# Local attention scores and dots in 64-wide tiles of TensorE, with output rows of two segments joined before the transpose

**Profiler page.** One profiled execution on the slowest core, in us unless ns is written; L12 is line 12 of the kernel. 1 busy time (PEld: TensorE's weight loads), 2 busy tenths in 40 slices (PEclk: granted clock), 3 DMA queues, 4 the chain that ended last, 5 costly groups with the idle time before them and its releaser, 6 DMA issues. The chain is left out here.

```text
span 1483.6 us, 23873 instructions
## 1 busy us (share of the span) xinstructions
PE 1236.1 (83%) x8724; PEld 1005.1 (68%) x8724; DVE 799.4 (54%) x2154; ACT 592.2 (40%) x1560; POOL 425.8 (29%) x460
## 2 busy tenths in 40 slices
PE   5976562559999999999999999999999873996454
PEld 4543231448888988988988988898898752653222
DVE  6731114446676676676676676676676425741111
ACT  3111111434555555555555555555555411201111
POOL 0212221023334334334334324324324300022222
PEclk9996775889999999999999999999999986998766
DMA  9639984100000000000000000000000106828994
GB/s 278 186 115 287 252 194 102 55 13 2 16 1 19 19 1 19 19 1 19 19 1 19 19 1 19 19 2 19 19 1 5 61 4 194 216 89 215 257 261 92
DMA packets 98905, 116.15 MB, mean 78 GB/s; under 512 B 5600, under 2 KB 94704, under 8 KB 98544
## 3 DMA queue, kind: packets, MB, share of 16 engines
q1 hardware_dynamic: 89968, 93.76, 24.8%
q0 software_dynamic: 8832, 21.01, 5.3%
HBM read 98.99 MB, written 15.76 MB: 77 GB/s over the span
## 5 line engine op out<-in xcount | busy, mean ns | idle before, releaser
L779 POOL TENSOR_TENSOR addend<-vraw,nb_head 128x1024 f32<-128x1024 f32 x64 | 152.8, 2387 | 538.3 <-ACT vraw L1042 538.3
L1056 ACT COPY mem<-bank 128x258 f32<-128x258 f32 x240 | 90.2, 376 | 355.3 <-PE bank L928 340.5
L928 PEld LDWEIGHTS bank<-outs,pad 128*128 128x128 f32 x960 | 129.4, 192 | 63.8 <-issue 33.7
L796 POOL TENSOR_TENSOR pad<-neg_sk,own_half 128x256 f32<-128x256 f32 x240 | 145.0, 612 | 94.1 <-PE bank L928 87.8
L928 PE MATMUL bank<-outs,pad 128*128 128x129 f32 x960 | 159.2, 288 | 15.1 <-DVE outs L1218 12.4
L916 PE MATMUL bank<-mem,sg_kq 128*128 128x129 f32 x1024 | 163.5, 282 | 2.9 <-ACT mem L1056 2.9
L1218 DVE SCALAR_TENSOR_TENSOR outs<-bank,rden,addend 128x128 f32<-128x128 f32 x512 | 156.5, 347 | 9.0
L916 PEld LDWEIGHTS bank<-mem,sg_kq 128*128 128x128 f32 x1024 | 139.6, 193 | 21.3 <-ACT mem L1056 18.3
L946 PE MATMUL bank<-wo,x_sb 128*128 128x256 f32 x512 | 145.7, 392 | 2.1 <-ACT x_sb L1063 1.2
L867 PE MATMUL bank<-wv,xnT 128*128 128x128 f32 x1024 | 135.0, 275 | 4.8 <-DVE addend L1200 4.8
L1211 DVE RECIPROCAL rden<-bank 128x2 f32<-128x2 f32 x256 | 43.8, 171 | 168.7 <-PE bank L916 164.9
(11 more groups left out here) (154 smaller groups left out, 2331.7 us busy)
## 6 DMA issues: line engine op xcount, KB each, us to landing
wg<-in_w_gate SPq DMA_DIRECT2D x32, 704.0 KB, 10.1
wu<-in_w_up SPq DMA_DIRECT2D x32, 704.0 KB, 11.9
wd<-in_w_down SPq DMA_DIRECT2D x32, 384.0 KB, 12.5
wd<-in_w_down SPq DMA_DIRECT2D x32, 320.0 KB, 13.8
dispatch_table<-xw POOLq DMA_DIRECT2D x2, 2560.0 KB, 11.1
x_sb<-in_x SPq DMA_DIRECT2D x4, 512.0 KB, 5.9
tok_row<-slot_tokens POOLq DMA_DIRECT2D x2, 1024.0 KB, 5.8
ffn_sum<-x_sb POOLq DMA_DIRECT2D x4, 512.0 KB, 3.5
```

The costliest lines, as they stand in the source:

```text
L779: nc.gpsimd.tensor_tensor(addend[r][:, t0:t0 + 4, :, :], vraw[:, :, :].unsqueeze(2).broadcast_to([P, 4, 2, DV]), nb_head[r][:, :].unsqueez ...
L796: nc.gpsimd.tensor_tensor(pad[s % PADS][:, :, :], neg_sk[r][:, s // 2:NT:NT // 2, :], own_half[:, s % 2:s % 2 + 1].unsqueeze(2).broadcast_ ...
L928: mm = nc.tensor.matmul(bank[4][:, b * BM:b * BM + MV], pad[s % PADS][:, b, :], outs[s % 2][:, b, :], start=(s == 0 and b == 0), stop=True ...
L1056: nc.scalar.copy(mem[:, :, :], bank[4][:, :].rearrange("p (b c) -> p b c", c=BM)[:, :, 0:MV]).then_inc(mem_ready, 1)
```

**Starting point.**

| what | value |
|---|---|
| median of 3 runs | 1482.72 us |
| profiled execution | 1485.4 us, span 1483.6 us |
| TensorE matmul (PE) busy, whole span | 1236.1 us (83%) |
| PE busy, 550 to 750 us | 200.00 of 200.00 us, granted clock 1.00 |
| VectorE, ScalarE, GpSimd busy, 550 to 750 us | 137.31, 111.94, 72.04 us |
| blocks in 350 to 1150 us (copies of `probT`, L1052) | 58 of 64 |
| idle of weight loads (PEld) before `update` L928, 350 to 1150 us | 45.1 us |

**Computes.**

```python
def step(carry, seg):                      # lax.scan over 16 segments
    mem, z = carry
    qq, kk, vv = seg                       # [batch 2, head 16, 64, 128]
    sigma_q = elu(qq) + 1.0
    scores = where(causal_mask, einsum('bhsk,bhtk->bhst', qq, kk) / scale, -inf)   # 64 x 64
    att_dot = softmax(scores) @ vv
    att_mem = sigma_q @ mem / (sigma_q @ z)
    sigma_k = elu(kk) + 1.0
    delta = vv - sigma_k @ mem / (sigma_k @ z)
    mem_new = mem + einsum('bhsk,bhsv->bhkv', sigma_k, delta)
    z_new = z + sigma_k.sum(-2)
    att = beta * att_mem + (1.0 - beta) * att_dot
    return (mem_new, z_new), att.reshape(B, 64, H * 128) @ Wo
```

**Change tried.** Scores of the two segments of a tile are computed alone, as calls of 64 x 64 on column tiles of TensorE, and two tiles share one square of 128 x 128, so mask, maximum, exponential, copy and transpose work on half the columns. The dots become eight calls with 64 x 64 weights in the four quadrants of the array, into two banks. GpSimd copies the query rows of every odd segment into the free half of the even segment's buffer (`merge_rows`; four buffers in place of two), and one transpose serves two segments; its copy out of PSUM (`copy_attT`) is spread over two segments. `update` waits for each batch entry's rows by itself, and the output projection's calls stand at other places.

```diff
-                outs = [sb(scope, f"outs{i}", [P, B, MV]) for i in range(2)]
+                outs = [sb(scope, f"outs{i}", [P, B, MV]) for i in range(4)]
...
+                    def merge_rows(h, s):
+
+                        pool.wait_ge(mem_psum, NUP * h + s)
+                        pool.wait_ge(out_ready, 2 * NSEG * h + (2 * s + 2))
+                        nc.gpsimd.tensor_copy(outs[(s - 1) % 4][0:SEG, :, 0:DV], outs[s % 4][0:SEG, :, 0:DV]).then_inc(rows_merged, 1)
...
+                            if bl:
+                                merge_rows(h, s - 1)
+                            elif not first:
+                                merge_rows(h - 1, NSEG - 1)
...
+                            merge_rows(h, s + 1)
...
-                            for t in range(4):
-                                mm = nc.tensor.matmul(bank[0][:, t * P:(t + 1) * P], qraw[:, t, :], kraw[:, t, :], start=True, stop=True)
+                            for j in range(2):
+                                for g in range(2):
+                                    sc = slice(g * SEG, (g + 1) * SEG)
+                                    for m in range(2):
+                                        mm = nc.tensor.matmul(bank[0][m * SEG:(m + 1) * SEG, (2 * j + g) * SEG:(2 * j + g + 1) * SEG],
+                                                              qraw[:, 2 * j + m, sc], kraw[:, 2 * j + m, sc], start=True, stop=True,
+                                                              tile_position=(0, m * SEG))
                             mm.then_inc(s_psum, 1)
 
                         def probsT():
                             pe.wait_ge(p_ready, 16 * h + (4 * bl + 4))
-                            for t in range(4):
-                                mm = nc.tensor.transpose(bank[0][:, t * P:(t + 1) * P], prob[:, t, :], ident)
+                            for j in range(2):
+                                mm = nc.tensor.transpose(bank[0][:, j * P:(j + 1) * P], prob[:, j, :], ident)
                             mm.then_inc(pt_psum, 1)
 
                         def dots():
                             pe.wait_ge(pt_ready, 4 * h + (bl + 1))
                             pe.wait_ge(v_rest, 4 * h + (bl + 1))
                             pe.wait_ge(v_raw, 4 * h + (bl + 1))
-                            for t in range(4):
-                                mm = nc.tensor.matmul(bank[2][:, t * P:(t + 1) * P], probT[:, t, :], vrest[:, t, :], start=True, stop=True)
+                            for j in range(2):
+                                for m in range(2):
+                                    for g in range(2):
+                                        rows = slice(g * SEG, (g + 1) * SEG)
+                                        mm = nc.tensor.matmul(bank[2 + 4 * g][m * SEG:(m + 1) * SEG, j * P:(j + 1) * P],
+                                                              probT[rows, j, m * SEG:(m + 1) * SEG], vrest[rows, 2 * j + m, :],
+                                                              start=True, stop=True, tile_position=(g * SEG, m * SEG))
                             mm.then_inc(dot_psum, 1)
...
+                        elif h:
+                            pe.wait_ge(out_ready, 2 * NSEG * h)
...
-                        if s % 4 == 0:
-                            pe.wait_ge(attT_ready, 4 * h + s // 4)
                         pe.wait_ge(pad_ready, NUP * h + (s + 1))
-                        pe.wait_ge(out_ready, 2 * NSEG * h + (2 * s + 2))
                         for b in range(B):
+                            pe.wait_ge(out_ready, 2 * NSEG * h + (2 * s + 1 + b))
                             mm = nc.tensor.matmul(bank[4][:, b * BM:b * BM + MV], pad[s % PADS][:, b, :],
-                                                  outs[s % 2][:, b, :], start=(s == 0 and b == 0), stop=True, skip_group_check=True)
+                                                  outs[s % 4][:, b, :], start=(s == 0 and b == 0), stop=True, skip_group_check=True)
                         if s == 0:
                             mm = nc.tensor.matmul(bank[4][:, DV:2 * BM:BM], ident, z_init[:, :],
                                                   start=False, stop=True, skip_group_check=True)
                         mm.then_inc(mem_psum, 1)
 
-                    def transpose_out(h, s):
+                    def transpose_out(h, p):
+                        pe.wait_ge(rows_merged, 8 * h + (p + 1))
+                        if p % 2 == 0 and 4 * h + p // 2 > 0:
+                            pe.wait_ge(attT_ready, 8 * h + p)
                         for b in range(B):
-                            mm = nc.tensor.transpose(bank[5 + b][:, (s % 4) * P:(s % 4 + 1) * P],
-                                                     outs[s % 2][:, b, 0:DV], ident)
+                            mm = nc.tensor.transpose(bank[5][:, (2 * b + p % 2) * P:(2 * b + p % 2 + 1) * P],
+                                                     outs[2 * p % 4][:, b, 0:DV], ident)
                         mm.then_inc(attT_psum, 1)
 
                     def project_out(h, r, c):
 
                         if c == 0:
                             pe.wait_ge(wo_loaded, 16)
-                            pe.wait_ge(attT_ready, 4 * h + 4)
+                            pe.wait_ge(attT_ready, 8 * h + 8)
                         mm = nc.tensor.matmul(bank[7][:, 0:D], attT[r][:, c * P:(c + 1) * P], wo[:, c, :], start=(c == 0), stop=(c == ROWG - 1))
                         if c == ROWG - 1:
                             mm.then_inc(wo_psum, 1)
+
+                    WO_AT = ((0, (3, 3)), (2, (1, 1, 2, 3, 3)), (7, (1, 1, 2, 3)), (11, (1, 1, 2, 3, 3)))
...
-                                wo_part = [lambda c=4 * bl + i: project_out(h - 1, n, c) for i in range(4)]
-                                after[1].append(wo_part[0])
-                                before[2].append(wo_part[1])
-                                after[3] += wo_part[2:]
+                                c0, parts = WO_AT[bl]
+                                for sub in parts:
+                                    after[sub].append(lambda c=c0: project_out(h - 1, n, c))
+                                    c0 += 1
...
-                                    transpose_out(h, s)
-                                else:
-                                    pe.wait_ge(out_ready, 2 * NSEG * h + 2 * NSEG)
+                                if s and s % 2 == 0:
+                                    transpose_out(h, s // 2 - 1)
+                                elif s == 0 and not first:
+                                    transpose_out(h - 1, NSEG // 2 - 1)
...
-                                nc.scalar.activation(prob[:, t, :], smask[:, t, :], ACT.Exp, bias=sh[:, t:t + 1], scale=SCALE,
+                                nc.scalar.activation(segs(prob)[:, t, :], segs(smask)[:, t, :], ACT.Exp, bias=sh[:, t:t + 1], scale=SCALE,
                                                      accum_out=rs[:, t:t + 1]).then_inc(p_ready, 1)
...
-                        nc.scalar.copy(probT[:, :, :], bank[0][:, :].rearrange("p (t c) -> p t c", c=P)).then_inc(pt_ready, 1)
+                        nc.scalar.copy(probT[:, 0:2, :], bank[0][:, 0:2 * P].rearrange("p (t c) -> p t c", c=P)).then_inc(pt_ready, 1)
...
-                    def copy_attT(h, r, j):
-                        act.wait_ge(attT_psum, NSEG * h + (4 * j + 4))
-                        dst = attT[r].rearrange("p (c b j m n) -> p j b m n c", b=B, c=ROWG, j=4, m=2)[:, j]
-                        src = psum[:, 5:7, :].rearrange("p b (m x) -> p b m x", m=2)[:, :, :, SEG:SEG + P]
-                        for m in range(2):
-                            mm = nc.scalar.copy(dst[:, :, m, :, :], src[:, :, m, :].rearrange("p b (n c) -> p b n c", c=ROWG))
-                        mm.then_inc(attT_ready, 1)
...
+                    def copy_attT(h, r, j, u):
+                        act.wait_ge(attT_psum, 8 * h + (2 * j + 2))
+                        dst = attT[r].rearrange("p (c b j m u n) -> p j b m u n c", b=B, c=ROWG, j=4, m=2, u=2)[:, j]
+                        src = bank[5].rearrange("p (b m u x) -> p b m u x", b=B, m=2, u=2)
+                        nc.scalar.copy(dst[:, :, :, u, :, :], src[:, :, :, 1 - u, :].rearrange("p b m (n c) -> p b m n c", c=ROWG)
+                                       ).then_inc(attT_ready, 1)
...
+                                    if sub < 3 and bl:
+                                        copy_attT(h, r, bl - 1, sub - 1)
+                                    elif sub < 3 and not first:
+                                        copy_attT(h - 1, 1 - r, 3, sub - 1)
...
-                            nc.vector.tensor_tensor(smask[:, :, :], bank[0][:, :].rearrange("p (t c) -> p t c", c=P),
-                                                    causal.unsqueeze(1).broadcast_to([P, 4, P]), ALU.add).then_inc(s_masked, 1)
```

(60 more changed lines are left out.)

**After the run.** Change in run time: -3.1%.

The changed kernel takes 1437.74 us (median of 4 runs, 1433.6 to 1447.28) against 1484.63 us of the kernel before in the same comparison: a ratio of 0.9689, 95% interval 0.96 to 0.9778. Runs of one kernel differ by 14 to 22 us, much of it outside the attention (in the eight traces of this document, one of each kernel, what lies outside its memory reads takes 592.7 to 605.4 us), so the attention is also measured inside the traces, by the starts of the memory reads. The view of one line gives them (durations in ns, then first and last start in us).

The account below looks back on a forecast made before the run. TensorE, never idle, was taken to bound the attention: 0.23 + 0.47 + 0.96 - 0.5 = 1.15 us a block, cut to 0.85, saves 51 us over 60 blocks; with some 4 us in the last head, 1427 us (1388 to 1465).

Parts of the forecast that it names:

- the premise that TensorE has no idle time: Attention: TensorE is busy 200.00 of 200.00 us, so a shorter list of work shortens the time, 13.8 us a block.
- the scores: Scores in each block: two column tiles with half the columns take half of 0.97 us, 0.48 us saved.
- the allowance: Attention blocks: a quarter taken off the net 1.15 us, for short-filled segments waiting for VectorE or ScalarE, leaving 0.85 us.
- the separate wait of the update: Update in the last head: waiting for each batch entry's rows separately saves some 4 us.
- The transposes: TensorE in each block: probabilities' transposes fall from four to two, 0.23 us; outputs' from eight to four, 0.47 us.
- Tiles side by side: Scores and dots: small calls run together on tiles, as in the feed-forward layer, at 0.03 us a record.
- The change between full array and tiles: TensorE in each block: four changes cost an estimated 0.1 to 0.15 us each, 0.5 us lost.
- The dots: Dots in each block: four quadrants take half of 0.97 us, 0.48 us saved.
- "VectorE ... [has] room for ... the smaller dots": Attention: VectorE, busy 137 us of 200, has room for the joining copies and the smaller dots.

Follow-up runs that it names:

- the full squares: Changed kernel with scores, mask, exponential, transposes of the probabilities and dots put back to full 128 x 128 squares: 1458.07 us, ratio to the kernel before 0.981.

**Why the prediction was right in sum, and where its terms missed.**

The forecast was 1427 us, between 1388 and 1465; the measurement is 1437.74 us. The main cause is the one it named, TensorE's list of work in the attention, but in half of the places only. A block is four segments of a head, and the work of the next head is spread over them: the projection of the queries and the dots go into the first, the projection of the keys into the second, the scores into the third, the rest of the values and the transposes of keys and probabilities into the fourth. In the first and the fourth segment TensorE's list set the pace, and there the change made it shorter. With the time of four transposes put back into the fourth segment, as many as it had lost, and nothing else, that segment took 3.74 us where it holds two calls of the output projection, as it had before the change (3.75; 3.31 in the changed kernel), and the first fifteen of the sixteen heads, from the first read to the last head's first update, took 824.8 us instead of 799.6. That is 25.2 us, of 33.9 that the change brought there.

In the second and the third segment the premise that TensorE has no idle time, and that a shorter list is a shorter time, did not hold even before. The update there came 0.76 us behind the start of the first of VectorE's two rows, its results for the two batch entries (the mean of 56 blocks, in both segments; the least is also 0.76), right behind the second row, though TensorE showed 200.00 of 200.00 us busy. The timeline of the kernel before has both:

```profile
700.24 0.61 DVE L1218 SCALAR_TENSOR_TENSOR outs<-bank,rden,addend 128x128 f32<-128x128 f32 x2
700.62 0.40 PE L846 MATMUL bank<-xnT_hi,wqk_lo 128*128 128x512 f32 x1
701.00 0.68 PE L928 MATMUL bank<-outs,pad 128*128 128x129 f32 x4
...
702.72 1.13 PE L888 MATMUL bank<-kraw,qraw 128*128 128x128 f32 x8
703.38 0.61 DVE L1218 SCALAR_TENSOR_TENSOR outs<-bank,rden,addend 128x128 f32<-128x128 f32 x2
703.69 0.60 PE L946 MATMUL bank<-wo,x_sb 128*128 128x256 f32 x2
704.13 0.69 PE L928 MATMUL bank<-outs,pad 128*128 128x129 f32 x4
```

That the sum came out near is in part luck: the gain of the scores, 0.48 us a block before the allowance, did not come, and a call of the output projection that the change moved behind the update lost 17.4 us, while the separate wait of the update brought 15.5 us in the first fifteen heads, where nothing was forecast for it. The terms, one by one:

- **The transposes** were sized at 0.23 us a block for the probabilities and 0.47 for the outputs, 0.12 for each. The pace held: the fourth segment got 0.21 us longer with the full squares, and so the two more transposes of the probabilities, put back, and 0.43 with four transposes put back. The place did not wholly: two of the outputs' four transposes went out of the second segment, where the update waited for VectorE, and what they brought there was not measured alone.
- **Tiles side by side.** That the small calls would run together, read off the feed-forward layer, held: sixteen records of the dots take 0.42 us where eight full ones took 0.97. The change between full array and tiles was estimated at 0.1 to 0.15 us, without a row to show it, and around the quadrants of the dots appears as 0.17 us of idle on either side. The dots saved 0.20 us net (the first segment of a block is 3.22 us against 3.42 with full dots), where 0.48 less two changes, about 0.23, had been forecast.
- **The scores** were the step that failed: "half the time for the scores ... 0.48 us saved". They do take 0.55 us instead of 0.97, but the time is not gained. Behind them the update waits for VectorE, 31.7 us in 57 blocks. With the scores made twice the first fifteen heads took 800.1 us, against 799.6. Before the change the scores and one call of the output projection filled the time until VectorE was done; the change shrank the scores and moved the call behind the update, onto the path. With the call put back ahead of the update the third segment fell from 3.84 to 3.41 us and the first fifteen heads by 17.4 us.
- **"VectorE ... [has] room for ... the smaller dots"** was true of the sum, 137 us in 200, and false at that place. Ahead of the third segment's division VectorE has a list without a gap, and its share of the dots is placed by two operations of 0.43 us instead of one of 0.69:

```profile
703.54 0.69 DVE L1179 TENSOR_SCALAR ke<-bank 128x512 f32<-128x512 f32 x1 [0.24 <-PE bank L860]
704.15 0.68 DVE L1186 SCALAR_TENSOR_TENSOR sg_kq<-bank,prob 128x512 f32<-128x512 f32 x1
704.75 0.86 DVE L1230 TENSOR_TENSOR addend<-bank,rr 64x256 f32<-64x256 f32 x2
705.64 0.17 DVE L1242 RECIPROCAL rden<-bank 128x2 f32<-128x2 f32 x1
705.85 0.61 DVE L1247 SCALAR_TENSOR_TENSOR outs<-bank,rden,addend 128x128 f32<-128x128 f32 x2
706.34 0.68 PE L952 MATMUL bank<-outs,pad 128*128 128x129 f32 x4 [0.54 <-DVE outs L1247]
```

  These lines of the changed kernel's timeline show the division starting right behind the second placing, and the update 0.49 us behind the start of the first row. With one placing left out, and with it the local part of a quarter of the rows, the first fifteen heads took 774.2 us, 25.4 less.
- **The separate wait of the update** was sized at "some 4 us in the last head". Put back to one wait, the last head took 4.9 us more, near the 16 x (2.86 - 2.60) = 4.2 us by its cycle at full clock (it also had a little less clock, 0.95 against 1.00 in its later part). The term missed the first fifteen heads, which took 15.5 us more: in the second and the third segment the update then started 0.76 us behind the start of the first row, as before the change, where the changed kernel has 0.57 and 0.50. The two delays of a block overlap and cost some 0.25 us together.
- **The allowance** of a quarter for segments with short filling stood in the right place and was too small: 33.9 us came instead of 51 in the first fifteen heads.

In the first fifteen heads, tried alone, four transposes in the fourth segment are worth 25.2 us, the separate wait 15.5, the compact squares 14.7, and the moved call lost 17.4. These numbers can't be added up to the 33.9 us measured: the first and the third both hold the two transposes of the probabilities, 0.21 us a block. The joining by GpSimd, the spreading of the copies, and the calls of the output projection that moved into the second segments were not undone alone, so their shares stay open.

The Trainium skill, "TensorEngine Tiling (Array Packing)", section Performance Considerations, warns that tiling speeds up TensorE but not the emptying of PSUM, which may then be the limit. The trace agrees: the operations that bring the quadrants' dots out of PSUM, 0.86 us for two, are the last of VectorE's list ahead of the division for which the third segment's update waits, and without one of them that segment took 3.42 us instead of 3.84.

**What to carry to other kernels.**

Ask of each call that gets shorter what the next instruction on its engine waits for: time taken from a stretch that ends in a wait is free room, to be filled with work from a stretch that doesn't, and never a place to take work out of. A small busy share of the helping engine says nothing of the list that stands ahead of the one operation that the bottleneck needs; look there in the timeline. An engine that is always busy by the profile may still be held by another: where its operation starts at the same short distance behind another engine's result in every block, that result sets the time. Give each consumer its own wait where two results come one behind the other.

**What the runs showed of the hardware.**

- Changing between the full array and 64 x 64 quadrants left TensorE's weight loads idle for 0.17 us each time. The Trainium skill, "TensorEngine Tiling (Array Packing)", section Key Properties, says that a change of tiling mode drains the engine; the trace agrees, with this price.
- On VectorE, half the columns don't take half the time: a placing of 64 x 512 took 688 ns on average and one of 64 x 256 419 ns, so that splitting one into two adds 2 x 419 - 688 = 150 ns.
- TensorE's matmuls busy for 200.00 of 200.00 us did not mean that TensorE waited for nobody. In the second and the third segment of the blocks before the change the update started right behind VectorE's second row, 0.76 us behind the start of the first, and with a wait for each row it started at 0.57 and 0.50 us. The matmuls' row showed no idle time there, presumably because the modelled ends of the matmuls ahead cover it; the row of the weight loads did, 45.1 us ahead of the update between 350 and 1150 us.
